# GpSimd's scale products ordered behind VectorE's unpacking of the same quarter

### What does this kernel compute?

```python
xn = _layernorm(x)                                   # x: 4 x 1024 x 512, f32
qkv = xn @ Wqkv + bqkv                               # 16 heads of 32
scores = einsum('bhid,bhjd->bhij', q, k) * scale + alibi_causal_bias
s = (softmax(scores) @ v) @ Wo + bo
# the gate: an FFN whose weights are 4-bit codes, 8 in a word, with an f16 scale per 128 inputs
w_gu = _dequant_fp4(gate_up_packed, gate_up_scales, 128)   # 2816 x 512
w_down = _dequant_fp4(down_packed, down_scales, 128)       # 512 x 1408
gate, up = split(einsum('bsh,oh->bso', xn, w_gu))
y = einsum('bsi,hi->bsh', silu(gate) * up, w_down)
out = x + s * silu(y / rms(y))
```

### What was edited?

Ahead of product q of batch k, GpSimd waits until the OR of quarter q of batch k, the last of VectorE's three instructions on it, is done. Nothing else changes; `lay_scales(k, q)` stands at the same place in GpSimd's queue, and `decode(k, q)` in VectorE's.

```diff
--- before.py
+++ after.py
@@ -534,6 +534,7 @@
 
                 _, _, no, ng = batches[k]
                 n = no * ng // 4
+                pool.wait_ge(codes, 4 * k + q + 1)
                 if q == 0:
                     if k < 2:
```

### Where does the old version spend its time?

How to read it: one execution, slowest core, us unless ns; L and a number is a source line. 1 busy time by engine, 2 the same in 40 slices (tenths; PEclk the granted TensorE clock), 3 DMA queues, 4 the chain that set the end, 5 groups by cost and what they waited for, 6 DMA issues and landing times.

```text
span 276.3 us, 5606 instructions; the slowest of 8 cores (273.5 to 276.3 us)
## 1 busy us (share of the span) xinstructions
PE 245.2 (89%) x1931; PEld 143.8 (52%) x1931; DVE 224.6 (81%) x483; ACT 181.0 (66%) x378; POOL 129.8 (47%) x157
## 2 busy tenths in 40 slices
PE   7298979999677877899999979898899999999994
PEld 3143524465344544565666646455566665666541
DVE  4368999778999989898779989989878767967335
ACT  2414547578857767876797978686597759778420
POOL 2014977906736168443342949364233313214783
PEclk9779999999999999999999999999999999999999
DMA  6999002220202011014020101011115201140004
GB/s 151 298 274 249 26 0 57 58 59 5 52 2 57 5 29 30 15 47 128 19 59 12 49 15 45 20 39 30 31 29 181 58 13 47 19 135 4 1 2 152
DMA packets 14764, 17.29 MB, mean 63 GB/s; under 512 B 3088, under 2 KB 9360, under 8 KB 14608
## 3 DMA queue, kind: packets, MB, share of 16 engines
q1 hardware_dynamic: 14736, 16.93, 22.4%
HBM read 9.58 MB, written 1.05 MB: 38 GB/s over the span
## 4 chain that ended last, share of the span: by engine, by line
PE 52%; DVE 25%; ACT 8%; issue 8%; DMA 3%; POOL 1%; SPq 1%; ACTq 0%; DVEq 0%; POOLq 0%
PE work L653 28%; PE pt L645 9%; DVE pt_sb L1008 5%; DVE signs L1032 5%; PE ops L758 4%; DMA h_region<-in_wqkv 3%; DVE scores_sb L1051 3%; PE longs L738 3%; DVE code_bits L1032 3%; ACT scores_sb L868 2%; PE pt L674 2%; ACT pt_sb L842 2%; PE longs L772 2%; PE work L691 2%; DVE xT L1006 1%
## 5 line engine op out<-in xcount | busy, mean ns | idle before, releaser
L1008 DVE SCALAR_TENSOR_TENSOR pt_sb<-pt,pt_sb 128x512 f16<-128x512 f32 (+1 forms) x96 | 54.7, 597 | 19.2 <-ACT pt_sb L842 18.6
L653 PE MATMUL work<-xT,wgu_sb 128*128 128x512 f16 x264 | 64.5, 379 | 0.4 <-POOL wgu_sb L531 0.4
L868 ACT ACTIVATE scores_sb<-scores_sb,mn 128x256 f32<-128x256 f32 (+1 forms) x64 | 52.7, 824 | 3.7 <-DVE mn L1051 3.7
L842 ACT ACTIVATE pt_sb<-pt 128x512 f16<-128x512 f32 (+1 forms) x96 | 46.4, 515 | 11.0 <-PE pt L645 10.8
L645 PE MATMUL pt<-ident,scores_sb 128*128 128x128 f32 x320 | 46.2, 274 | 0.8 <-DVE pt_sb L1008 0.3
L645 PEld LDWEIGHTS pt<-ident,scores_sb 128*128 128x128 f32 x320 | 37.0, 141 | 13.1 <-issue 5.1
L653 PE MATMUL work<-xT,wqkv_sb 128*128 128x512 f16 x144 | 35.1, 379 | 1.4 <-DVE xT L1006 0.6
L546 POOL TENSOR_TENSOR x_region<-ident,scales_in 128x512 f16<-128x512 f16 (+2 forms) x36 | 35.4, 998 | 0.1
L653 PEld LDWEIGHTS work<-xT,wgu_sb 128*128 128x128 f16 x264 | 23.6, 98 | 21.8 <-issue 0.9
L1051 DVE CUSTOM_DVE_ANT_0 scores_sb<-longs,dist 128x1024 f32<-128x1024 f32 (+1 forms) x32 | 34.5, 1078 | 0.0
L572 POOL TENSOR_TENSOR h_region<-th,h_region 128x512 f16<-128x512 f32 x11 | 12.9, 1175 | 45.4 <-ACT h_region L916 45.4
(11 more groups left out here) (84 smaller groups left out, 371.8 us busy)
## 6 DMA issues: line engine op xcount, KB each, us to landing
k<-qk_nat SPq DMA_DIRECT2D x64, 64.0 KB, 2.0
h_region<-in_wqkv SPq DMA_DIRECT2D x12, 256.0 KB, 8.3
q<-qk_nat SPq DMA_DIRECT2D x64, 32.0 KB, 1.8
x_region<-in_x SPq DMA_DIRECT2D x3, 512.0 KB, 9.7
x_region<-in_wo SPq DMA_DIRECT2D x1, 1024.0 KB, 6.3
x_region<-in_x SPq DMA_DIRECT2D x1, 1024.0 KB, 6.7
out<-x_region SPq DMA_DIRECT2D x4, 256.0 KB, 2.1
code_region<-in_gu_packed SPq DMA_DIRECT2D x1, 704.0 KB, 10.0
```

Source lines behind the costliest of these rows:

```text
L653: mm = nc.tensor.matmul(dst, *terms[i], start=(i == 0), stop=(i == n - 1))
L842: nc.scalar.activation(dst, src, ACT.Copy, scale=scale).then_inc(unit_hi, 1)
L868: nc.scalar.activation(scores_of[n], scores_of[n], ACT.Exp, bias=mn[:, s % 4:s % 4 + 1], scale=-1.0, accum_out=sums[:, h % 2, TILE[n]:TILE ...
L1008: nc.vector.scalar_tensor_tensor(out=dst, in0=src, scalar=scale, in1=hi, op0=ALU.mult, op1=ALU.subtract).then_inc(unit_lo, 1)
```

### How fast was the old version?

| | before |
|---|---|
| time, median of 3 runs | 277.68 us (277.35 to 278.67) |
| profiled execution, its own time / its span | 278.12 us / 276.3 us |
| TensorE matmul (PE) busy | 245.2 us, 89% |
| VectorE (DVE) busy | 224.6 us, 81% |
| ScalarE (ACT) busy | 181.0 us, 66% |
| GpSimd (POOL) busy | 129.8 us, 47% |
| granted TensorE clock of the slowest core | 0.988 |
| L546, the scale products, 36 of them | 35.4 us, mean 998 ns |
| L1032, second mask-and-shift, 36 of them | 22.1 us, mean 615 ns |
| L1034, the OR, 36 of them | 23.3 us, mean 646 ns |
| chain that ended last, by engine | PE 52%, DVE 25%, ACT 8%, issue 8% |

### What was predicted before the run?

TensorE's queue sets the end mid-kernel, but between about 66 and 112 us the chain often runs through VectorE's unpacking. Meetings worth 7 to 8 us, halved to about 4: 277.7 - 4 = 273.7 us, range 270.7 to 277.0.

### What happened to the run time?

Faster: a run takes 3.1% less time than it did.

The changed kernel takes 268.86 us (median of 10 runs; before 277.54 us, median of 10), a ratio of 0.9689 with a 95% interval of 0.9671 to 0.9708: 3.1% faster, some 8.7 us.

The account below looks back on a forecast made before the run.

Parts of the forecast that it names:

- The cause: Between about 66 and 112 us: GpSimd's products lengthen VectorE's unpacking in the chain; each meeting removed gives about 0.77 us.
- The first step that failed: In the loop, TensorE or ScalarE takes over the chain as VectorE gets shorter; expect half, about 4 us.
- 7 to 8 us from meetings: Loop and before it: estimated gain from taking product meetings with unpacking off the chain, about 0.77 us each.
- meetings with GpSimd's other work: Unpacking beside the low halves of queries, keys and weights: these meetings stay; no separate gain was given.
- what VectorE does behind the unpacking: After a quarter's OR, beside the moved product of 1.0 to 1.1 us: VectorE's next work reads PSUM.
- the ten meetings that the forecast counted: Product meetings with unpacking in the chain: some eight in the loop and two before it, about 0.77 us each.
- the first products end some 2.5 us later: Prologue: GpSimd's later products push the first keys' low half, but VectorE's codes were the first weight turn's later input anyway.
- The strongest way to the other side: Loop: held GpSimd delivers low halves and head output late, TensorE and copies wait, 279.5 us; slower by over 0.5%: 0.07.

### Why was the prediction wrong in its size?

**The cause was right.** The forecast was that GpSimd's scale product stops VectorE's unpacking of the 4-bit codes (two mask-and-shift instructions and an OR per quarter of a batch), and that a wait that parts them makes the kernel faster, from 277.7 to 273.7 us. It took 268.9 us. The main cause of the 8.7 us is that: VectorE's unpacking stands still while certain GpSimd instructions run, and the wait makes these meetings rarer. All unpacking took 59.3 us before and 48.2 us after, and VectorE was busy 10.4 us less for the same instructions. With the wait let go two instructions earlier, so that GpSimd was held nearly as long but the product met the rest of the unpacking, the kernel took 277.0 us, all but as before. With the products of the loop cut to nearly nothing and no wait at all, it took 269.5 us.

**The first step that failed: half of what is taken from the chain is lost to other engines.** The forecast took 7 to 8 us from meetings and halved it, since TensorE or ScalarE would take over. The stretches of the trace before say otherwise. In attention steps 4 to 20 VectorE was busy in 57.3 of 60.2 us and TensorE in 49.0, in steps 32 to 44 VectorE in 38.3 of 41.7 us and TensorE in 36.4; in between TensorE was busy for all of 34.3 us. All that the loop's unpacking lost less after the change lay in the first and the third stretch. There 11.6 us less of VectorE gave 10.6 us, of which 1.0 us went again in the second: 9.6 us of time for 11.5 us of VectorE, and not half.

**The second, and the larger part of the miss: the wait also shields the unpacking from the rest of GpSimd's queue.** The forecast said that meetings with GpSimd's other work, the subtractions that make the low halves of queries, keys and weights, stay, which put this term at nothing. They did not stay: beside such work unpacking lasted 14.4 us too long before and 9.4 us after, beside products 10.3 and 4.5 us. GpSimd runs in order, so a product that waits for the OR also keeps what stands behind it from starting during the unpacking. With the wait moved behind the product, so that the product met the unpacking as before and only the rest was held, the kernel took 271.9 us; with the wait kept and the product put last in its step, 272.8 us; with the wait ahead of the product in its old place, 268.9 us. Each job alone is worth some 2% (5 to 6 us), both together 3.1%, so the two gains overlap in part. The product put last is the case that comes nearest to what the forecast counted. There all unpacking took 5.4 us less, not 7 to 8, and the kernel some 5 us less, not half of it. That the forecast's 4 us comes near these 5 us is luck, as two errors nearly cancel; the other 3 to 4 us of the 8.7 us are the shield. One assumption was also too simple: what VectorE does behind the unpacking doesn't always read PSUM. Its splitting of the weights has two SBUF inputs, and after the change one such instruction in the loop, at 75.82 us, met a product and took 1.47 us, where 0.68 us is usual.

**Ahead of the loop nothing was gained.** Two of the ten meetings that the forecast counted stood there. After the change that stretch has more long unpacking in the chain, not less (ten pieces against four), and yet the loop starts at the same time on the slowest cores, within 0.1 us; with the waits in the loop alone the kernel took 268.1 us. The forecast also said that the first products end some 2.5 us later, at no cost. They ended 1.5 us later (38.8 us against 37.3 us), and no cost shows.

**The strongest way to the other side did not come.** It was that GpSimd, held behind VectorE, would hand over low halves and head outputs later, and TensorE would wait. GpSimd did wait 30.8 us for the OR, but it took this from waits that it had anyway, of the kernel before

```profile
POOL h_region L572 <- ACT h_region L916: 45.4, 11, 6.1
POOL qk_nat L523 <- ACT qk_nat L861: 23.5, 9, 8.0
```

and after:

```profile
POOL x_region L547 <- DVE code_bits L1035: 30.8, 19, 7.8
POOL h_region L573 <- ACT h_region L917: 29.1, 11, 6.1
...
POOL qk_nat L523 <- ACT qk_nat L862: 4.3, 4, 1.5
```

(who waits for whom, us in total, times, longest). Its waits for ScalarE ahead of these low halves fell from 68.9 to 33.4 us: it arrives later and finds its input ready. GpSimd has 1% of the chain of waits before and after.

What stays open: what a microsecond of VectorE is worth in general. One more mask-and-shift per quarter in the changed kernel cost 4.5 us for 8.4 us of VectorE's busy time, while the change gave 8.7 us for 10.4 us.

### What carries over to other kernels?

When an instruction of VectorE has a short and a long duration in the trace, look for the GpSimd instruction that ends just ahead of each long one's end. Look also whether meetings follow each other: here an instruction that had been held by one GpSimd instruction was followed by the next just as GpSimd's next began. One wait on the engine with slack could break this chain. Count what stands behind the waiting instruction in its queue as well, since it is moved too. Price the time saved in the stretches where it lies, by which engine is busy there, not by the kernel's average.

### What did the runs show of the hardware?

- VectorE's mask-and-shift (one SBUF input) and OR (two) stand still until a GpSimd product or subtraction that reads and writes SBUF has ended, and end 0.14 to 0.16 us and 0.27 to 0.29 us after it (48 of 54 long ones in the traces before and after). A product that started 0.16 us ahead of the OR made it 1.16 us long.
- It goes both ways: after the change GpSimd's subtraction for the queries and keys at 76.70 us, which began while VectorE split a weight block with two SBUF inputs (75.82 us, 1.47 us long), took 1.61 us, where some 1.16 us is usual. I had looked for the cost on VectorE alone.
- A held instruction hands the meeting on: all six mask-and-shifts of 1.12 us beside products in the loop before came right behind one that a subtraction had held. After the change the mask-and-shift held at 77.21 us (1.25 us) was followed by instructions of 0.28 and 0.43 us.
- A wait put in to part two instructions can bring a third into the way: VectorE's splitting of the weights took 8.9 us in 12 instructions before and 9.5 us after.
